# Half-height score matmuls for the row maxima in a fused attention kernel: two heads a time, the second in the upper 64 rows of TensorE

### What does this kernel compute?

```python
# attention 1: H = 16, dh = 8, causal, q and k turned by rope
scores = jnp.einsum('bhqd,bhkd->bhqk', q, k) / jnp.sqrt(jnp.float32(dh))
scores = jnp.where(causal[None, None], jnp.float32(-1000000000.0), scores)
attn = jax.nn.softmax(scores, axis=-1)
out = jnp.einsum('bhqk,bhkd->bhqd', attn, v)
...
x = _layernorm(x + out @ wo, axis=-1)
# attention 2: the same with w_qkv, w_proj, of _layernorm(x), and no mask
x1 = x + _msa(_layernorm(x, ln1_w, ln1_b), w_qkv, w_proj)
y = x1 + _moe_mlp(_layernorm(x1, ln2_w, ln2_b), gate_w, gate_b, w1, w2)
x = _layernorm(x + y, axis=-1)
```

### Which lines change?

The units no longer use 96 rows. The 9 products are cut to 8 (64 rows). Heads 0 and 1 of a group keep their stack in qs and ks, rows 0 to 63; for heads 2 and 3 two new buffers, qx and kx, hold a further copy in rows 64 to 127, loaded by six more DMAs an iteration. The units of heads j and j + 2 follow each other in the order, and a step issues unit 0 and unit 1 one after the other, before the scores of heads 0 and 1. Units 2 and 3 stay apart, with the values between them; the next step's unit 0 follows unit 3. The mask matmuls, the scores and the values are as before.

```diff
@@ max_units
-        for j in range(HG):
+        for pair in range(HG // 2):
             for qb in range(QPC * qc, QPC * qc + QPC):
                 for ck in range(NCH):
                     w = min(CH, (qb + 1) * P - ck * CH) if causal else CH
                     if w > 0:
-                        units.append((j, qb, ck, w))
+                        units += [(pair, qb, ck, w), (pair + HG // 2, qb, ck, w)]
@@ build
+            m["qx"] = both.enter_context(nc.sbuf_tensor("qx", [P, SLOTS, NCH, HG // 2, CH], BF16))
+            m["kx"] = both.enter_context(nc.sbuf_tensor("kx", [P, SLOTS, HG // 2, T], BF16))
@@ attention
-    STACK_IN, M_IN = 16 * 2 * PARTS, 16 * PARTS
+    STACK_IN, M_IN = 16 * 4 * PARTS, 16 * PARTS
@@ load, for each part p
                     sp.dma_start(ks[rows, slot, :, :], k_parts).then_inc(stacks_in[slot], 16)
+                    n = min(PARTS, (HALF - PARTS * DH * p) // DH)
+                    rows = slice(HALF + PARTS * DH * p, HALF + PARTS * DH * p + n * DH)
+                    q_part = m["parts_q"][p, :, :, bass.ds(start + HG // 2, HG // 2), :].rearrange("d c j t -> d c (j t)")
+                    sp.dma_start(qx[rows, slot, :, :, :],
+                                 q_part.unsqueeze(0).to_broadcast([n, DH, NCH, HG // 2 * CH])
+                                 ).then_inc(stacks_in[slot], 16)
+                    k_parts = m["parts_k"][0:n, :, bass.ds(start + HG // 2, HG // 2), :].rearrange("p d j t -> p d (j t)")
+                    sp.dma_start(kx[rows, slot, :, :], k_parts).then_inc(stacks_in[slot], 16)
@@ scores_for_max
-                mm = nc.tensor.matmul(ring[bank][:, 0:w], qs[0:MROW, slot, qb // QPC, j, qb % QPC * P:qb % QPC * P + P],
-                                      ks[0:MROW, slot, j, ck * CH:ck * CH + w], start=True, stop=not diagonal)
+                q_cols, k_cols = slice(qb % QPC * P, qb % QPC * P + P), slice(ck * CH, ck * CH + w)
+                if j >= HG // 2:
+                    mm = nc.tensor.matmul(ring[bank][:, 0:w], qx[HALF:, slot, qb // QPC, j - HG // 2, q_cols],
+                                          kx[HALF:, slot, j - HG // 2, k_cols], start=True, stop=not diagonal)
+                else:
+                    mm = nc.tensor.matmul(ring[bank][:, 0:w], qs[0:HALF, slot, qb // QPC, j, q_cols],
+                                          ks[0:HALF, slot, j, k_cols], start=True, stop=not diagonal)
@@ step
                 unit(0)
+                unit(1)
                 scores(it, slot, h, 0)
-                unit(1)
                 scores(it, slot, h, 1)
                 unit(2)
```

More of the change, by code:

```diff
@@ L36 @@
 FIXED = 64
+HALF = P // 2
 MROW = 96
@@ L124, in probabilities @@
             return inner.enter_context(nc.sbuf_tensor(f"{name}_probs", [P, PROBS, 2, CH], F32))
[L126 to L150, removed]
+        with ExitStack() as both:
+            m["qx"] = both.enter_context(nc.sbuf_tensor("qx", [P, SLOTS, NCH, HG // 2, CH], BF16))
+            m["kx"] = both.enter_context(nc.sbuf_tensor("kx", [P, SLOTS, HG // 2, T], BF16))
+            with ExitStack() as inner, nc.Block() as block:
+                m["probs"] = probabilities(inner, "a1")
+                w = load_attention_1(nc, inner, block, m, t, sem)
+                projected = project(nc, inner, block, m, w, "a1", sem)
+                attended = attention(nc, inner, block, m, "a1", True, projected, sem)
+                attended["prime"]()
+                projected["emit"](range(projected["items"]), True)
+                attended["emit"](range(attended["opening"]), True)
+            with ExitStack() as inner, nc.Block() as block:
+                m["probs"] = probabilities(inner, "a2")
+                closed = close_attention(nc, inner, block, m, "a1", m["x"], m["x1"], True, sem)
+                w = load_attention_2(nc, inner, block, m, t, closed, sem)
+                projected = project(nc, inner, block, m, w, "a2", sem)
+                attended = attention(nc, inner, block, m, "a2", False, projected, sem)
+                half = projected["items"] // B
+                attended["prime"]()
+                closed["first"]()
+                projected["emit"](range(half // 2), False)
+                closed["second"]()
+                projected["emit"](range(half // 2, half), True)
+                closed["back"]()
+                projected["emit"](range(half, projected["items"]), True)
+                attended["emit"](range(attended["opening"]), True)
+                clear_slots(nc, inner, block, m, sem)
@@ L546, in attention @@
     qs, ks, vst = m["qs"], m["ks"], m["vst"]
+    qx, kx = m["qx"], m["kx"]
     probs = m["probs"]
```

### Where does the old version spend its time?

One profiled execution on the slowest core, in us unless ns is written; L12 is line 12 of the kernel. 1 busy time (PEld: TensorE's weight loads), 2 busy tenths in 40 slices (PEclk: granted clock), 3 DMA queues, 4 the chain that ended last, 5 costly groups with the idle time before them and its releaser, 6 DMA issues. The chain is left out here.

```text
span 934.4 us, 16036 instructions
## 1 busy us (share of the span) xinstructions
PE 793.1 (85%) x4958; PEld 331.7 (35%) x4959; DVE 644.0 (69%) x1365; ACT 471.4 (50%) x588; POOL 179.7 (19%) x336
## 2 busy tenths in 40 slices
PE   5504999998999997559999999899999999970695
PEld 3201344443444434321233333233333332160685
DVE  2904888876878833739888888788888886052364
ACT  1400166564565574320566666566666667920342
POOL 2300102110110201420101010010001011045387
PEclk9955599999999999765899999999999999975798
DMA  7244022102101000250020101010201000462221
GB/s 170 50 110 144 4 52 53 32 22 55 33 21 53 3 1 10 68 144 25 2 52 3 52 1 52 3 52 2 52 2 52 1 1 2 131 180 73 77 88 30
DMA packets 32563, 45.80 MB, mean 49 GB/s; under 512 B 6811, under 2 KB 25388, under 8 KB 31332
## 3 DMA queue, kind: packets, MB, share of 16 engines
q1 hardware_dynamic: 30276, 40.35, 15.9%
q0 software_dynamic: 1600, 3.36, 1.1%
q10 hardware_dynamic: 608, 1.07, 0.5%
HBM read 28.74 MB, written 12.93 MB: 45 GB/s over the span
## 5 line engine op out<-in xcount | busy, mean ns | idle before, releaser
L894 DVE TENSOR_REDUCE a_maxima<-mx 128x1 f32<-128x512 f32 (+3 forms) x896 | 514.0, 627 | 131.7 <-PE mx L750 76.2
L877 ACT ACTIVATE a_probs<-st 128x1024 f32<-128x1024 f32 x448 | 394.4, 931 | 318.3 <-PE st L760 185.1
L747 PE MATMUL mx<-ks,qs 96*128 96x512 bf16 (+3 forms) x896 | 322.8, 389 | 62.0 <-issue 47.9
L760 PE MATMUL st<-qs,ks 128*128 128x512 bf16 (+3 forms) x896 | 253.9, 360 | 1.7 <-ACT a_probs L877 1.5
L777 PE MATMUL po<-a_probs,vst 128*32 128x512 f32 (+3 forms) x1792 | 219.3, 562 | 0.6 <-ACT a_probs L877 0.6
L747 PEld LDWEIGHTS mx<-ks,qs 96*128 96x128 bf16 x896 | 82.0, 99 | 316.0 <-DVE a_maxima L894 207.3
L706 POOL TENSOR_TENSOR a_mparts<-a_mrows,a_zeros 16x128 bf16<-16x128 f32 x32 | 14.2, 444 | 594.4 <-DVEq L910 594.4
L760 PEld LDWEIGHTS st<-qs,ks 128*128 128x128 bf16 x896 | 84.7, 98 | 85.2 <-ACT a_probs L877 21.5
L777 PEld LDWEIGHTS po<-a_probs,vst 128*32 128x32 f32 x1792 | 35.4, 108 | 82.7 <-issue 71.6
L750 PE MATMUL mx<-mask_qk,identb 128*128 128x128 bf16 x256 | 58.3, 237 | 0.0
L763 PE MATMUL st<-mask_kq,identb 128*128 128x128 bf16 x256 | 50.7, 220 | 0.0
(11 more groups left out here) (158 smaller groups left out, 522.6 us busy)
## 6 DMA issues: line engine op xcount, KB each, us to landing
qs<-parts_q SPq DMA_DIRECT2D x48, 192.0 KB
ks<-parts_k SPq DMA_DIRECT2D x48, 192.0 KB
w<-in_L_ffn_w SPq DMA_DIRECT2D x8, 512.0 KB, 7.8
parts_q<-a_probs SPq DMA_DIRECT2D x12, 256.0 KB, 4.8
parts_k<-a_probs SPq DMA_DIRECT2D x12, 256.0 KB, 5.1
slots<-no_token SPq DMA_DIRECT2D x1, 2955.5 KB, 12.1
moe_taken<-slots SPq DMA_DIRECT2D x23, 128.5 KB, 2.2
qs<-nothing SPq DMA_DIRECT2D x1, 1536.0 KB
```

Of the source, the lines that this page charges most:

```text
L747: mm = nc.tensor.matmul(ring[bank][:, 0:w], qs[0:MROW, slot, qb // QPC, j, qb % QPC * P:qb % QPC * P + P], ks[0:MROW, slot, j, ck * CH:ck ...
L760: mm = nc.tensor.matmul(st[pair][:, jj, 0:w], ks[:, slot, j, kb * P:kb * P + P], qs[:, slot, qc, j, q0:CH], start=True, stop=not diagonal)
L877: nc.scalar.activation(probs[:, (2 * h + pair) % PROBS, :, 0:w], st[pair][:, :, 0:w], ACT.Exp).then_inc(exp_done, 1)
L894: nc.vector.tensor_reduce(maxima[:, slot, qb // QPC, QPC * j + qb % QPC, ck:ck + 1], ring[bank][:, 0:w], X, ALU.max).then_inc(ring_read, 1)
```

### How fast was the old version?

| | us |
|---|---|
| median of 3 runs | 935.39 |
| range of the runs | 935.3 to 937.71 |
| span of the profiled execution | 934.4 |
| TensorE matmuls busy | 793.1 (85%) |
| VectorE busy | 644.0 (69%) |
| ScalarE busy | 471.4 (50%) |
| L894, reductions to maxima, x896 | 514.0 |
| L747, units, x896 | 322.8 |
| L760, scores, x896 | 253.9 |
| L777, values, x1792 | 219.3 |
| L750, masks of units, x256 | 58.3 |

### What did the forecast say?

TensorE was taken to bound both attentions. Pairs -41, changes of shape +96 and loads +8 summed to +63 us, taken as +52 for costs that hide: 987 us, slower, range 912 to 1015.

### What happened to the run time?

The edit cost 6.9% of the run time.

The changed kernel takes 1001.43 us (median of 4 runs, 999.47 to 1005.37), beside 936.55 us for the kernel before on the same chip: 1.0693 times as long, 95% interval 1.0659 to 1.0727, or 65 us more. The span of its profiled execution is 997.7 us.

A forecast was written before the change was run, and what follows sets the result against it.

The forecast's parts named there:

- changes of shape: TensorE in both attentions: 64-row units among taller matmuls add array changes, 31 us in attention 2 and 65 in attention 1.
- added loads: The added DMAs, 1.3 us of issue per q and k pair, delay each attention's first unit some 4 us: 8 us.
- pairs that run at once: Half-height units in different rows overlap on TensorE, saving 27 us in attention 2 and 14 us in attention 1.
- TensorE bounds the steps: In both attentions TensorE is busy 49.5 and 49.98 of 50 us, so little hides TensorE time that is added.
- Two half-height units run at once: Only unit 3 with the next unit 0, or unit 0 with unit 1, overlap, saving 0.21 us a step in attention 2.
- 800 changes of shape at 0.12 us each: 256 added changes in attention 2 and 544 in attention 1, priced from 0.10 us into and 0.15 out of 32-column values.
- Two changes against one pair: Each step of attention 2 adds 2 changes (31 us in all) and saves one unit of 512 columns (27 us).
- The discount of 11 us for costs that hide: Some changes would hide in waits and short masks, so the sum of +63 us was taken as +52.

### Why was the prediction right, with one term missing?

**The main cause, and the sum.** The kernel became 65 us slower (936.55 to 1001.43; predicted 987, range 912 to 1015) chiefly because TensorE must change the shape of its array on the way into and out of 64-row matmuls that stand among taller ones. These are the units: one matmul each of up to 512 key columns, from which VectorE takes row maxima; a step issues four of them, units 0 to 3, among its scores and its values. With all units on 96 rows again and all else of the change kept, the kernel took 958.05 us: the half-height matmuls cost 43 us net. With all units at half height but in the lower rows, where no two can run at once, it took 1039.41 us. That is 81 us more than with 96 rows, the cost of the changes of shape, and 38 us more than the changed kernel, the gain of the pairs. Both hold to some 4 us. The rest is the new order of issue, 17 us (alone it took 953.68 us for 936.69 before), and the added loads, 4.4 us (958.05 - 953.68).

| term | predicted, us | measured, us |
|---|---|---|
| pairs that run at once | -41 | -38 |
| changes of shape | +96 | +81 |
| added loads | +8 | +4.4 |
| new order of issue | not seen | +17 |
| sum | +63, taken as +52 | +65 |

**TensorE bounds the steps: right, but not at the turns.** It was busy for 49.5 and 49.98 of 50 us, and most of the cost of each change came out in the time: putting only the masked units of attention 1 back on 96 rows took away 416 changes and 34.6 us, 83 ns each, and left attention 2 as it was. A turn is a transpose behind unit 3, in 4 of the 16 steps of attention 2 and 4 of the 12 of attention 1. In those steps TensorE also waits for VectorE, as told below.

**Two half-height units run at once: right.** In the timeline of the changed kernel, attention 2, unit 3 (L762, upper rows) and the next unit 0 (L765, lower rows) start together (start us, length us, engine, line, what):

```profile
564.56 0.39 PE L762 MATMUL mx<-kx,qx 64*128 64x512 bf16 x1
564.56 0.39 PE L765 MATMUL mx<-ks,qs 64*128 64x512 bf16 x1
```

The median distance of such starts is 0.003 us, where it was 0.227 in the kernel before. The Trainium skill, "TensorE: Matmul & The Clock Gate", Part 3, Measured speedup vs the span model, counts about 4 ns from one tile to the next; the trace agrees, with 3 ns between the two starts.

**800 changes of shape at 0.12 us each: right in kind, the price a little too high.** The prediction took the price from the only changes that the kernel before had, into and out of the 32-column values, 0.10 and 0.15 us. The runs gave 81 us for 827 changes, 98 ns each. Between 64 and 128 rows it is 0.09 us one way (0.308 us from a unit to the scores, before 0.218) and 0.10 the other (0.312, before 0.215). The Trainium skill, "TensorEngine Tiling (Array Packing)", Key Properties, says that a change of the tiling mode, other than one of the tile, drains TensorE. The trace agrees in where the cost stands: 0.09 to 0.10 us at each change of height, none between the upper and the lower tile (0.003 us from start to start). The weights behind a change load only as their matmul starts (221.95 and 221.96 us at a mask of attention 1). How much of the 0.1 us is waiting for the array and how much is that load, no run here separates.

**Two changes against one pair: right.** In attention 2 a step without a turn has two changes more and one unit less in line; it went from 2.84 to 2.82 us. Of the 43 us net, 34.6 were the masked units of attention 1, whose masks on all rows bring changes but no pairs.

**The added loads, 8 us: right in kind.** The first unit of attention 1 came 3.5 us later and the stretch ahead of that of attention 2 grew by 3.2, where some 4 each were predicted; taking the loads out of the kernel with all units on 96 rows gave back 4.4 us.

**The place of unit 1: missed.** The prediction priced what TensorE does and not what it waits for. It put no price on unit 1 ahead of the scores. That is free in a step without a turn (2.83 us for 2.84). But at the turns the transposes take one of the three banks that the units use; unit 3, the turn and unit 0 fill the ring, and unit 1 waits for VectorE with the scores behind it. With unit 1 behind the first scores again in the steps after a turn only, the 953.68 us of the new order alone fell to 939.62. The new order of the heads by itself took 936.80 us for 936.84 and has no visible part in it. The last 3 us of the order were not traced further.

**Turns also break pairs: missed, and small.** The transposes use all 128 rows and stand between unit 3 and unit 0, so in attention 2 those steps have no pair and four changes more, where a plain step has two; that is why there were 827 and not 800. At the turns of attention 2 a step went from 3.58 us (new order alone, 96 rows) to 3.78 us. Four changes at 0.09 to 0.10 us would be 0.38 us: about half of them hid in the wait for the bank.

**The discount of 11 us for costs that hide: about the right size, mostly for another reason.** The three terms that the prediction named came to -38 + 81 + 4.4 = +47 us, not +63. Some cost did hide, at the turns. But short masks hid nothing (0.162 us from a mask to the next unit, before 0.060), and most of the difference is the price, 98 ns for 120, and the cheaper loads. The forecast of 987 us was 14 us low for want of the 17 us of the order. That the undiscounted +63 comes close to the measured +65 is luck: its errors cancel.

### What carries over to other kernels?

Half-height matmuls pay by the run of them, not by the single one: each entry into and each exit from the 64-row shape cost 0.09 to 0.10 us here, a pair of 512 columns gives 0.21, so a run of one pair only breaks even (a step of attention 2 went from 2.84 to 2.82 us), and a small full-height matmul (a mask, a transpose) in the midst turns it into a loss. Count the changes along TensorE's program order before the columns saved. And when producers are moved together in a ring of few buffers, look at the step in which something else takes a buffer too: what waits there blocks all that is behind it in order. Here that cost 14 us of 937.

### What did the runs show of the hardware that I had not expected?

A change from 64 rows to 32 columns costs as much as one from 96 rows to 32 columns (0.316 and 0.309 us behind 512 columns): the price is for the change, not for how far it goes, and a matmul on 96 rows counts as one of 128, as no gap stands between the two (0.218 us behind 512 columns). The change isn't hidden by short matmuls: a mask of 128 columns was followed by a unit after 0.162 us, where 0.060 us was enough before. It hardly depends on the clock: among the first units of attention 1, at a granted clock of 0.50 (1.2 GHz), the same distance was 0.222 us, before 0.107, or 0.115 us more, where it is 0.102 us more at full clock.
